# First attention's eight projections as three fp32r passes, and pipeline loops written out

**Profiler page.** One profiled execution on the slowest core, in us unless ns is written; L12 is line 12 of the kernel. 1 busy time (PEld: TensorE's weight loads), 2 busy tenths in 40 slices (PEclk: granted clock), 3 DMA queues, 4 the chain that ended last, 5 costly groups with the idle time before them and its releaser, 6 DMA issues.

```text
span 1367.1 us, 31453 instructions
## 1 busy us (share of the span) xinstructions
PE 1225.8 (90%) x9376; PEld 1077.2 (79%) x9376; DVE 1037.2 (76%) x3073; ACT 999.8 (73%) x2787; POOL 512.3 (37%) x741
## 2 busy tenths in 40 slices
PE   4999859999999999999868889999966999899997
PEld 3888739999999999999746778887854666678886
DVE  4778556777777777767678899988867888677775
ACT  1444439999989999999737778887864998556665
POOL 1455413432223232323353432222227652245555
PEclk8999969999999999999979999999997999999999
DMA  7000020000000000000000000000000000000001
GB/s 283 6 8 8 9 118 1 3 4 4 4 2 2 2 2 2 2 5 3 7 22 17 12 13 1 1 7 8 6 17 24 19 19 1 1 13 13 24 14 30
DMA packets 23643, 25.21 MB, mean 18 GB/s; under 512 B 2016, under 2 KB 22496, under 8 KB 23152
## 3 DMA queue, kind: packets, MB, share of 16 engines
q1 hardware_dynamic: 23536, 23.91, 5.4%
HBM read 21.70 MB, written 2.20 MB: 17 GB/s over the span
## 4 chain that ended last, share of the span: by engine, by line
PE 31%; DVE 11%; issue 6%; ACT 5%; POOL 1%; DVEq 0%; DMA 0%; POOLq 0%; ACTq 0%
PE bank L263 5%; PE bank L1071 4%; PE bank L264 4%; PE bank L265 4%; PE bank L1440 4%; DVE w_d L1567 2%; PE bank L1004 2%; PE bank L1016 2%; DVE st L290 1%; PE bank L1027 1%; PE bank L1081 1%; DVE xn L327 1%; PE bank L335 1%; ACT w_a L1458 1%; DVE w_d L1171 1%
## 5 line engine op out<-in xcount | busy, mean ns | idle before, releaser
L818 ACT ACTIVATE w_ab<-bank,pb 128x256 f32<-128x256 f32 x512 | 259.2, 506 | 16.1 <-PE bank L265 14.3
L909 DVE TENSOR_TENSOR lo_b<-w_ab,hi_b 128x512 fp32r<-128x512 f32 x256 | 185.4, 724 | 109.8 <-ACT hi_b L819 106.8
L819 ACT ACTIVATE hi_b<-bank,pb 128x256 fp32r<-128x256 f32 x512 | 261.9, 511 | 0.0
L926 POOL TENSOR_TENSOR sT<-sT,w_b 128x256 f32<-128x256 f32 x112 | 103.4, 923 | 260.2 <-DVE w_b L844 260.0
L263 PE MATMUL bank<-xp_hi,w_hi 128*128 128x256 f32 x512 | 166.8, 326 | 6.6 <-ACT hi_b L819 6.0
L263 PE MATMUL bank<-hi_b,w_hi 128*128 128x256 f32 x512 | 143.3, 280 | 0.3 <-DVE lo_b L909 0.3
L265 PE MATMUL bank<-xp_hi,w_lo 128*128 128x256 f32 x512 | 143.0, 279 | 0.0
L265 PE MATMUL bank<-hi_b,w_lo 128*128 128x256 f32 x512 | 142.9, 279 | 0.0
L264 PE MATMUL bank<-lo_b,w_hi 128*128 128x256 f32 x512 | 142.9, 279 | 0.0
L264 PE MATMUL bank<-xp_lo,w_hi 128*128 128x256 f32 x512 | 142.9, 279 | 0.0
L311 POOL TENSOR_TENSOR ve<-mv,epsilons 128x2 f32<-128x2 f32 x128 | 34.1, 267 | 230.4 <-DVE mv L294 230.2
(11 more groups left out here) (244 smaller groups left out, 3632.9 us busy)
## 6 DMA issues: line engine op xcount, KB each, us to landing
pw<-in_pw SPq DMA_DIRECT2D x1, 4096.0 KB, 14.7
gate<-modrow SPq DMA_DIRECT2D x64, 64.0 KB, 2.9
modb<-modrow SPq DMA_DIRECT2D x32, 128.0 KB, 2.9
X<-in_x SPq DMA_DIRECT2D x4, 512.0 KB, 10.9
out<-X SPq DMA_DIRECT2D x8, 256.0 KB, 2.8
pd<-in_pd SPq DMA_DIRECT2D x1, 1993.0 KB, 10.0
pa<-in_pa SPq DMA_DIRECT2D x1, 1921.5 KB, 10.3
pc<-in_pc SPq DMA_DIRECT2D x2, 773.5 KB, 5.1
```

The costliest lines, as they stand in the source:

```text
L818: nc.scalar.activation(r_b[:, k % 2, x], src, ACT.Relu, bias=bias)
L819: ins = nc.scalar.activation(hi_b[:, k % 4, x], src, ACT.Relu, bias=bias)
L909: nc.vector.tensor_tensor(out=lo_b[:, k % 4, :], in0=r_b[:, k % 2, :], in1=hi_b[:, k % 4, :].bitcast(fp32), op=ALU.subtract).then_inc(SB[" ...
L926: nc.gpsimd.tensor_tensor(out=sT[:, p, :], in0=sT[:, p, :], in1=gated_b[:, e % 2, :], op=ALU.add).then_inc(SB["s"], 1)
```

**Old kernel.**

| quantity | before |
|---|---|
| median of 3 runs | 1374.28 us (1372.86 to 1377.78) |
| profiled execution | 1369.27 us, span 1367.1 us |
| TensorE matmul / weight load busy | 1225.8 us (90%) / 1077.2 us (79%) |
| VectorE / ScalarE / GpSimd busy | 1037.2 us (76%) / 999.8 us (73%) / 512.3 us (37%) |
| instructions | 31453 |
| instruction queues of the DMA | 1.30 MB of 25.21 MB |

**Reference program.**

```python
h = _layernorm(x) * (1 + ca) + sa
x = x + ga * _L0_attn_ref(h, Wq, Wk, Wv, Wg, Wo, gnorm_w)

def _L0_attn_ref(x, Wq, Wk, Wv, Wg, Wo, gnorm_w):      # 4 heads, key width 32, value width 64
    q, k = x @ Wq.T, x @ Wk.T                          # 128 -> 128
    v, g = x @ Wv.T, x @ Wg.T                          # 128 -> 256
    q, k = _apply_rotary(q, k)
    q = q * HEAD_K ** (-0.5)
    o = _chunk_retention(q, k, v, gamma)               # equals (q k^T * decay) v with a causal decay
    o = o * jax.lax.rsqrt(jnp.mean(o * o, -1) + EPS) * gnorm_w
    o = o * (g * jax.nn.sigmoid(g))
    return o @ Wo.T
```

**Patch.** The eight projections of stage A become products of three fp32r passes. ScalarE rounds the weights once (`wa_hi`, two blocks) and reads each batch's transposed bank a second time for the rounded activations (`ha_hi`); VectorE subtracts to get the remainders (`wa_lo`, `ha_lo`). The projections now wait for the remainder. All pipelines, in A, B and C, are written out instead of looped; batch numbers and semaphore counts that were registers in the loops are now constants. Stage D had no loop.

```diff
-def pipeline(eng, lag, step, lead=0, peel=None):
-
-    peel = (lag + 2) // 2 * 2 if peel is None else peel
-    end = B - (lead + 1) // 2 * 2
-    for i in range(-lead, min(peel, B)):
+def pipeline(eng, lag, step, lead=0):
+
+    for i in range(-lead, B + lag):
         step(Step(i))
-    if peel < end:
-        with eng.Fori(peel // 2, end // 2) as j:
-            for u in range(2):
-                step(Step(j=j, u=u))
-    for i in range(max(peel, end), B + lag):
-        step(Step(i))
 
 def pipeline_of_two_layers(eng, lag, step, lead):
 
-    peel, end = (lag + 2) // 2 * 2, B - (lead + 1) // 2 * 2
-    for i in range(-lead, peel):
-        step(Step(i, layers=2))
-    with eng.Fori(peel // 2, end // 2) as j:
-        for u in range(2):
-            step(Step(j=j, u=u, layers=2, layer=0))
-    for i in range(end, B + peel):
-        step(Step(i, layers=2))
-    with eng.Fori((B + peel) // 2, B) as j:
-        for u in range(2):
-            step(Step(j=j, u=u, layers=2, layer=1))
-    for i in range(2 * B, 2 * B + lag):
+    for i in range(-lead, 2 * B + lag):
         step(Step(i, layers=2))
...
-        z_flat, w1_lo = overlaid([("Z", NW, fp32)], [("w1_lo", NW, fp32r)])
+        NA = 1024
+        z_flat, wa_hi, wa_lo, ha_hi_f, ha_lo_f, w1_lo = overlaid(
+            [("Z", NW, fp32)],
+            [("wa_hi", NA, fp32r), ("wa_lo", NA, fp32r), ("ha_hi", 2 * T, fp32r), ("ha_lo", 2 * T, fp32r)],
+            [("w1_lo", NW, fp32r)])
...
                 if s.live(2):
                     b, p = s.b(2), s.p(2)
-                    pe.wait_ge(LA["h"], LA.n("h", b + 1))
+                    pe.wait_ge(SA["lo"], SA.n("lo", b + 1))
                     pe.wait_ge(SA["y"], SA.n("y", b - 3))
+                    if s.i == 2:
+                        pe.wait_ge(wa_lo_ready, A_BLOCKS)
+                    at_v = columns(PACK_A, "wv")
                     for t in range(NT):
-                        ins = nc.tensor.matmul(banks[3][:, t * 256:(t + 1) * 256], hT[:, p, t * 128:(t + 1) * 128],
-                                               col(PACK_A, pa, "wv"), start=True, stop=True)
+                        tt = slice(t * 128, (t + 1) * 128)
+                        ins = product(banks[3][:, t * 256:(t + 1) * 256], ha_hi[:, p, tt], ha_lo[:, p, tt],
+                                      wa_hi[:, at_v], wa_lo[:, at_v], True, True)
                     ins.then_inc(SA["v_mm"], 1)
                     for c in range(2):
-                        wg = pa[:, columns(PACK_A, "wg").start + c * 128:columns(PACK_A, "wg").start + (c + 1) * 128]
-                        ins = nc.tensor.matmul(banks[0][:, c * T:(c + 1) * T], wg, hT[:, p, :],
-                                               start=True, stop=True)
+                        first = columns(PACK_A, "wg").start + c * 128
+                        ins = product(banks[0][:, c * T:(c + 1) * T], wa_hi[:, first:first + 128],
+                                      wa_lo[:, first:first + 128], ha_hi[:, p, :], ha_lo[:, p, :], True, True)
                     ins.then_inc(SA["gt_mm"], 1)
                     pe.wait_ge(SA["m"], SA.n("m", (b - 1) * H0 + 2))
                     pe.wait_ge(SA["rot"], SA.n("rot", b * 2))
                     for k, (w, ws) in enumerate((("wq", "wqs"), ("wk", "wks"))):
-                        nc.tensor.matmul(banks[1][:, k * T:(k + 1) * T], col(PACK_A, pa, w), hT[:, p, :],
-                                         start=True, stop=True)
-                        ins = nc.tensor.matmul(banks[2][:, k * T:(k + 1) * T], col(PACK_A, pa, ws), hT[:, p, :],
-                                               start=True, stop=True)
+                        for bank, name in ((banks[1], w), (banks[2], ws)):
+                            c = columns(PACK_A, name)
+                            ins = product(bank[:, k * T:(k + 1) * T], wa_hi[:, c], wa_lo[:, c], ha_hi[:, p, :],
+                                          ha_lo[:, p, :], True, True)
                     ins.then_inc(SA["qk"], 1)
...
         def act_a(act):
             def step(s):
+                if s.i == 0:
+                    act.wait_ge(in_a, 16)
+                    for j in range(A_BLOCKS):
+                        c = slice(j * NA // A_BLOCKS, (j + 1) * NA // A_BLOCKS)
+                        nc.scalar.activation(wa_hi[:, c], pa[:, c], ACT.Copy).then_inc(wa_hi_ready, 1)
...
                     nc.scalar.activation(hT[:, p, :], banks[0][:, 0:T], ACT.Identity,
                                          scale=modT[:, 1, at(b)], bias=modT[:, 0, at(b)]).then_inc(LA["h"], 1)
+                    act.wait_ge(SA["qk"], SA.n("qk", b - 1))
+                    nc.scalar.activation(ha_hi[:, p, :], banks[0][:, 0:T], ACT.Identity,
+                                         scale=modT[:, 1, at(b)], bias=modT[:, 0, at(b)]).then_inc(SA["hi"], 1)
...
         def dve_a(dve):
             def step(s):
+                if s.i == 1:
+                    for j in range(A_BLOCKS):
+                        c = slice(j * NA // A_BLOCKS, (j + 1) * NA // A_BLOCKS)
+                        dve.wait_ge(wa_hi_ready, j + 1)
+                        nc.vector.tensor_tensor(out=wa_lo[:, c], in0=pa[:, c], in1=wa_hi[:, c].bitcast(fp32),
+                                                op=ALU.subtract).then_inc(wa_lo_ready, 1)
...
                     nc.vector.tensor_tensor(out=og[:, p, :], in0=banks[7][:, :], in1=uA, op=ALU.mult)\
                         .then_inc(SA["og"], 1)
+                if s.live(1):
+                    b, p = s.b(1), s.p(1)
+                    dve.wait_ge(SA["hi"], SA.n("hi", b + 1))
+                    dve.wait_ge(SA["qk"], SA.n("qk", b - 1))
+                    nc.vector.tensor_tensor(out=ha_lo[:, p, :], in0=hT[:, p, :], in1=ha_hi[:, p, :].bitcast(fp32),
+                                            op=ALU.subtract).then_inc(SA["lo"], 1)
```

More of the change, by code:

```diff
@@ L159, in build @@
         NW = E0 * DF0
-        z_flat, w1_lo = overlaid([("Z", NW, fp32)], [("w1_lo", NW, fp32r)])
+        NA = 1024
[3 more added lines that the diff above has]
+            [("w1_lo", NW, fp32r)])
+        ha_hi = ha_hi_f[:, :].rearrange("p (a n) -> p a n", a=2)
+        ha_lo = ha_lo_f[:, :].rearrange("p (a n) -> p a n", a=2)
         Z = z_flat[:, :].rearrange("p (b t n) -> p b t n", b=B, t=NT)
@@ L244, in norm_signals @@
             return signals(f"st:2 mv:2 ve:{ve} rs xn:2 tp h", f"norm{k}_", batches)
-        SA = signals("qk rot:2 rotk v_mm v gt_mm th sg s:4 m:4 av:4 os sq u vr vc rrs rrw bc og wo y x")
+        SA = signals("hi lo qk rot:2 rotk v_mm v gt_mm th sg s:4 m:4 av:4 os sq u vr vc rrs rrw bc og wo y x")
         LA = norm_signals(0)
@@ L253, in build @@
         split_hi, split_done = sem("split_hi"), sem("split_done")
+        wa_hi_ready, wa_lo_ready = sem("wa_hi_ready"), sem("wa_lo_ready")
         block = ctx.enter_context(nc.Block())
@@ L265, in product @@
             return nc.tensor.matmul(out, w_lo, x_hi, start=False, stop=stop)
-        SPLIT_BLOCKS, D_BLOCKS = 8, 3
+        SPLIT_BLOCKS, D_BLOCKS, A_BLOCKS = 8, 3, 2
         def split_act(act, w, hi, n, blocks):
```

**After the run.** The kernel now needs 0.91% less time.

The changed kernel takes 1360.73 us (median of 6 runs, 1358.45 to 1363.68) against 1371.19 us for the kernel before (6 runs, 1369.04 to 1377.78): a ratio of 0.9909, 95% interval 0.988 to 0.9937. That is faster by somewhat under 1%, by 10.5 us between the medians (their own ratio is 0.9924, inside the interval). The profiled execution took 1360.74 us with a span of 1358.8 us; the kernel before was profiled in one of its shorter runs (1369.27 us at a mean granted clock of 0.963, where longer ones, up to 1379 us, had 0.956), so the two traces differ by 8.3 us only.

A forecast was written before the change was run, and what follows sets the result against it. The prediction took TensorE to bound both places the change touches. From 1374.3 us it subtracted 2.5 us for the first attention and 8 us for the transformer layers, giving 1364 us, 8 in 10 between 1353 and 1373 us.

The forecast's parts named there:

- First attention: Three-pass projections: 0.8 us shorter per batch, 0.35 kept over about 13 steps, 2 us given back at the start; 2.5 us gained.
- the wait for the delayed square: First attention: an extra ScalarE pass makes the square some 0.5 us later against 0.24 us of slack, so TensorE waits.
- First FFN: Writing out its loop gains nothing, because TensorE is saturated there already.
- Transformer layers: Writing out both loops gains 0.6 us per step, over eight steps of the second and six of the first: 8 us.
- The way to be slower that the prediction named: First attention: rounding and subtraction wholly between one batch's transposes and the next's projections, 16 us more, 1382 us; slower: 0.08.

**Why the prediction was right in its sum, and wrong in one step.**

**The main cause is the removal of the loops.** Written out alone, with the projections in fp32, the kernel took 0.9939 of the time before (0.9919 to 0.9958), about 8.4 us; with each loop run as a single iteration, which leaves no jump back and executes only 62 instructions more than written out, it took 0.992 (0.9896 to 0.9944). The three-pass projections alone, with the other loops put back, took 0.9982 (0.9959 to 1.0005), about 2.5 us, not clear of zero by itself. The whole change measured 0.9909 (0.988 to 0.9937), about 12.5 us by the same measure. The prediction was 1364 us, 10.5 us less than before (2.5 from the first attention, 8 from the transformer layers); measured were 1360.73 us, 10.5 us below the median of the runs of before beside it. That the two agree so closely is in part luck: a gain that the forecast left out and terms that it had too large or too small offset each other.

**First attention, 2.5 us forecast: right in size, by errors that cancel.** The forecast kept 0.35 us of a step's shorter projections, over 13 steps, and gave 2 us back at the start. Measured were 0.45 us a step over 11 steps (89.34 us against 94.26 us for the same eleven), and a fifth batch that comes 2.9 us later than with fp32 projections. The projections shrank from 3.63 to 3.05 us, not by the 0.8 us forecast, and the wait for the delayed square cost 0.13 us a step, not 0.45: two errors against each other, which is luck. The start costs more than a longer chain of splitting. In the changed kernel's trace the first projections begin at 24.15 us instead of 21.37 and 22.07 (the kernel before, and the one with the loops alone removed), after TensorE had waited since 12.9 us for the modulation and the normalisation, and they run at half the clock (granted 0.50, the lower of its two levels, 1.2 GHz): 24 passes at 0.213 us instead of 0.12. The clock fell again in the second and third batch. With 20 matmuls of no use in that wait the first batch got the full clock, and the first attention was 1 us ahead at its last batch. How much the first attention wins also hangs on the clock of the kernel that it is compared with: in the trace of the kernel before, where the granted clock is 1.00 from 26 to 166 us, the last batch's tanh starts at 151.68 us, only 0.1 us after the 151.57 us of the changed kernel; with the loops alone removed, where the clock fell once more near 40 us, it starts at 154.36 us.

**First FFN, nothing forecast: this step failed.** The prediction said that TensorE is saturated there and a loop costs nothing. A step took 30.16 us in the loop and takes 29.88 us written out, and the eleven intervals between starts that span the loop shrank by 2.6 to 3.0 us (331.40 us before, 328.37 us in the changed kernel, 328.77 us with the loops alone removed). TensorE was not saturated there: over three looped steps (90.48 us) the trace shows it idle for 1.56 us, waiting for a part that ScalarE rounds, and over the same steps written out (89.64 us) for 0.81 us, with the same busy time (88.92 and 88.83 us). So in these traces the loop's cost reaches TensorE through ScalarE, and ScalarE in turn waits longer for VectorE's results in the loop (0.62 us against 0.54 at one place of the step, 0.91 against 0.83 at another). In the looped first attention TensorE had no idle time at all in the middle steps (20.00 us busy of 20), and there the step kept its 8.57 us when the loop went.

**Transformer layers, 8 us forecast: right in that the loops cost there, a little large.** The forecast gave 0.6 of the 0.78 us between a looped and an earlier written-out step to the loop, and the rest to the gate. A looped step of the second layer lost 0.45 us on average, not 0.6: the stretch of seven steps fell from 67.50 to 64.32 us, and not to the 62 us of the earlier written-out steps, because the later steps take 0.34 us longer even without a loop (the gate multiplies in those steps alone; that it is the whole of the 0.34 is not shown). The first layer's loop lost 0.46 us a step (seven intervals took 73.68 us before and 70.47 us after). Over both layers, from the first batch's w2 matmul to the same point 25 steps later, the time fell from 240.63 to 233.59 us: 7.0 us.

**What a looped step loses** was taken apart with loops of four steps instead of two. In the second layer steps without a jump took 9.41 to 9.45 us, against 9.2 us written out; the step with the jump took 9.90 us. So some 0.25 us per step belongs to the counts and addresses that are registers in a loop, the only thing that I know to differ there, and 0.45 us to the jump. The FFN's traces show such a place: in the loop VectorE starts one operation 0.13 us after the end of the copy that it waits for, with a register instruction of 0.045 us in between, and written out 0.04 us after it. In the FFN the long body made its one jump cost 5.8 us in the profiled run, with a wait of 2.27 us on no semaphore in TensorE and a half clock after it; with two steps in the body no jump cost that. Around that jump, from 475 to 484 us, six blocks of instructions were fetched, against eleven in the 79 us ahead of it; the loop of two steps fetched none from 352 to 592 us, over three of its jumps. The Trainium skill, "Runtime: NRT & Kernel Launch", section "Instruction fetch mechanics", says that a taken branch out of the pages held on chip forces a fetch by DMA before execution goes on. The trace agrees, with six blocks beside the stall and none beside the jumps of the loop of two, which did not stall; that the fetch caused it is not shown by a run. In the second layer's loop of four steps a fetch stood beside the jump too (three blocks from 938 to 946 us), and that jump cost 0.45 us, no more than those of the loop of two.

**The way to be slower that the prediction named** was that rounding and subtraction stand wholly in the chain from one batch's transposes to the next batch's projections, at 1 us per batch. It did not happen: in the timeline the remainder is ready at 107.64 us (VectorE's subtraction, 107.18 plus 0.46), and the projections that read it start after the variance matmuls of 108.35 us. Only the square's delay, 0.13 us a step, showed on TensorE.

**What to carry to other kernels.**

Read the cost of a loop from the same steps looped and written out, after taking off what only some steps do: here 0.28 us of 30 us and 0.45 us of 9.6 us, on steps that several engines share, and nothing in the first attention. Before calling TensorE saturated, add up its idle time over whole steps and look at what ended it: with 98% busy it still waited 0.52 us a step for ScalarE, and the loop made 0.25 us of that; with no idle time the loop cost nothing. A faster steady state must first repay its start: here the fifth batch came 2.9 us later, as much as six steps won, and a TensorE idle for 9 us ahead of the first batch ran its first passes at the half clock.

**What the runs showed of the hardware that was not expected.**

- One iteration of four FFN steps jumped back once, and that jump took 5.8 us, with TensorE idle for 2.27 us on no semaphore and six blocks of instructions fetched within 9 us; the loops of two steps fetched none over three jumps and showed no such stall in the same stage.
- Loop steps without a jump still took 0.25 us (of 9.2) and 0.2 us (of 29.9) longer than the same steps with constants.
- TensorE ran 24 passes at 0.213 us each at granted clock 0.50, and after it had reached 1.00 at 30 us it fell again to 0.62 in the stretch from 32 to 36 us, after 2.5 us of waiting for GpSimd.
